# The modulation product and the attention coefficients of an adaptive-norm block: quarters of shift and scale together, or halves of each apart

**Profiler page.** One profiled execution on the slowest core, in us unless ns is written; L12 is line 12 of the kernel. 1 busy time (PEld: TensorE's weight loads), 2 busy tenths in 40 slices (PEclk: granted clock), 3 DMA queues, 4 the chain that ended last, 5 costly groups with the idle time before them and its releaser, 6 DMA issues.

```text
span 522.7 us, 6005 instructions; the slowest of 8 cores (516.1 to 522.7 us)
## 1 busy us (share of the span) xinstructions
PE 463.0 (89%) x2360; PEld 341.4 (65%) x2360; DVE 230.5 (44%) x488; ACT 179.9 (34%) x236; POOL 61.0 (12%) x120
## 2 busy tenths in 40 slices
PE   0677786657778999999999999999999999999997
PEld 0122253314445688888888887888888888888885
DVE  3889413665765233856244565223243522233100
ACT  2778754235543313333142332222332422112100
POOL 5999600000020110000000000000000000000000
PEclk9999997666778799999999999999999999999999
DMA  8999995871372018132523322253302433432200
GB/s 259 332 344 345 337 317 205 282 256 67 114 250 119 2 40 323 45 117 80 234 89 126 116 82 80 82 191 119 123 0 67 171 116 130 132 114 92 75 21 20
DMA packets 13851, 78.58 MB, mean 150 GB/s; under 512 B 1536, under 2 KB 1664, under 8 KB 10240
## 3 DMA queue, kind: packets, MB, share of 16 engines
q1 hardware_dynamic: 13824, 78.20, 43.3%
HBM read 76.10 MB, written 2.10 MB: 150 GB/s over the span
## 4 chain that ended last, share of the span: by engine, by line
PE 76%; DMA 8%; DVE 8%; ACT 5%; issue 2%; SPq 0%; POOL 0%; DVEq 0%; ACTq 0%; POOLq 0%
PE ps L969 12%; PE ps L971 12%; PE ps L970 12%; PE ps L993 8%; PE ps L996 8%; PE ps L995 7%; DMA xt<-x 7%; PE ps L929 3%; PE ps L852 2%; PE ps L843 2%; PE ps L930 2%; PE ps L922 2%; PE ps L828 2%; ACT scaled L431 1%; ACT sq L383 1%
## 5 line engine op out<-in xcount | busy, mean ns | idle before, releaser
L969 PE MATMUL ps<-x_hi,w_hi 128*128 128x512 f32 x296 | 115.4, 390 | 0.0
L971 PE MATMUL ps<-x_hi,w_lo 128*128 128x512 f32 x296 | 115.2, 389 | 0.0
L970 PE MATMUL ps<-x_lo,w_hi 128*128 128x512 f32 x296 | 115.1, 389 | 0.0
L663 DVE TENSOR_TENSOR w_lo<-w_raw,w_hi 128x1024 fp32r<-128x1024 f32 x43 | 53.6, 1255 | 71.1 <-ACT w_hi L447 70.9
L993 PE MATMUL ps<-h_hi,d_hi 128*128 128x512 f32 x176 | 68.5, 389 | 0.0
L996 PE MATMUL ps<-h_hi,d_lo 128*128 128x512 f32 x176 | 68.5, 389 | 0.0
L447 ACT CAST w_hi<-w_raw 128x1024 fp32r<-128x1024 f32 x43 | 44.9, 1051 | 68.1 <-DMA w_raw<-wgu 67.3
L995 PE MATMUL ps<-h_lo,d_hi 128*128 128x512 f32 x168 | 65.4, 389 | 0.0
L969 PEld LDWEIGHTS ps<-x_hi,w_hi 128*128 128x128 f32 x296 | 55.6, 188 | 12.3 <-issue 0.8
L970 PEld LDWEIGHTS ps<-x_lo,w_hi 128*128 128x128 f32 x296 | 55.6, 188 | 11.6
L971 PEld LDWEIGHTS ps<-x_hi,w_lo 128*128 128x128 f32 x296 | 55.6, 188 | 11.5
(11 more groups left out here) (127 smaller groups left out, 484.6 us busy)
## 6 DMA issues: line engine op xcount, KB each, us to landing
wm<-wmod SPq DMA_DIRECT2D x12, 2048.0 KB, 11.1
w_raw<-wgu SPq DMA_DIRECT2D x42, 512.0 KB, 4.6
xt<-x SPq DMA_DIRECT2D x16, 1024.0 KB, 14.5
d_raw<-wdn SPq DMA_DIRECT2D x16, 704.0 KB, 4.3
out<-x_f SPq DMA_DIRECT2D x8, 256.0 KB, 4.2
w_raw<-wgn SPq DMA_DIRECT2D x1, 512.0 KB, 4.4
const_t<-small_in SPq DMA_DIRECT2D x1, 75.5 KB, 5.2
```

What stands on the lines that cost most here:

```text
L663: v.tensor_tensor(w_lo[slot_of(m)][:], w_raw[slot_of(m)][:], w_hi[slot_of(m)][:].bitcast(F32), ALU.subtract).then_inc(w_done, 1)
L969: mm(to, hi[:, w], x_hi[:, k, :], start=k == 0, stop=False)
L970: mm(to, hi[:, w], x_lo[:, k, :], start=False, stop=False)
L971: ins = mm(to, lo[:, w], x_hi[:, k, :], start=False, stop=k == KD - 1)
```

**Old kernel.**

- time, median of 2 runs: 524.03 us (523.85 to 524.22)
- the profiled execution: 524.87 us, span 522.7 us (slowest core; cores 516.1 to 522.7)
- busy over the span: PE 463.0 us (89%), DVE 230.5 (44%), ACT 179.9 (34%), POOL 61.0 (12%)
- 60 to 90 us: PE busy 23.8 of 30, granted clock 0.89, DMA 0.78
- 90 to 120 us: PE busy 15.8 of 30, granted clock 0.54 to 0.67, DMA 0.63 to 0.94
- 120 to 150 us: PE busy 24.6 of 30, granted clock 0.59 to 0.83
- 150 to 180 us: PE busy 25.4 of 30, granted clock 0.70 to 0.96
- 200 to 522 us: PE busy 319.0 of 322, granted clock 1.00, DMA 0.30

**Task.**

```python
mod = (silu(c) @ wmod).reshape(2, 6, 1, 1024)        # c (2, 1024), wmod (1024, 6144)
sa, ca, ga, sb, cb, gb = (mod[:, i] for i in range(6))
ga, gb = (sign(g) * max(abs(g), 0.25) for g in (ga, gb))   # sign(0) is 1
h = layernorm(x) * (1 + ca) + sa                     # x (2, 2048, 1024)
# attention: for each feature l, the two batches are the two "tokens", the 2048 positions the width
q = transpose(h, (2, 0, 1))                          # (1024, 2, 2048)
prob = softmax(einsum('lnc,lmc->lnm', q, q) / sqrt(2048))
x = x + ga * (h + transpose(einsum('lnm,lmc->lnc', prob, q), (1, 2, 0)))
h = layernorm(x) * (1 + cb) + sb
x = x + gb * ((silu(h @ W_gate.T) * (h @ W_up.T)) @ W_down.T)   # W_gate, W_up (2752, 1024)
```

**Patch.** Four things. Parts 0 to 3 are now shift half 0, scale half 0, shift half 1, scale half 1, each multiplied when the engine's order comes to it; the scores are computed for halves of the features in place of quarters, their shift terms ahead of the scale's arrival, and the last gate part is loaded and multiplied in two pieces. Part 0 is multiplied right behind the sums, and the turns of the core's own x all follow the sums. The turned columns of parts 0 to 5 go to banks of their own. The coefficient `minus` of x (minus mean times inverse deviation) is computed by one VectorE instruction in place of two on GpSimd; the constant terms of the sums are spread by one small matmul and added when the turned sums are taken, in place of four matmuls of 512 columns; the raw turned pieces are copied by VectorE, the normalised ones by ScalarE. The gate takes one link of VectorE's chain less.

```diff
+    TURNED_OF = (0, 1, 4, 5, 6, 7, 7, 7, 7, 7)
     TURN_BANKS = (4, 5, 6)
     turned_stat = ps[:, TURNED, 0:KD * NSTAT]
+    turned_const = ps[:, ROWS[1], 0:NSTAT]
...
-        return ps[:, TURNED, 64 + group * NCOL * NB:64 + (group + 1) * NCOL * NB]
+        return ps[:, TURNED_OF[group], 64 + group * NCOL * NB:64 + (group + 1) * NCOL * NB]
...
+                if j == LAST_GATE:
+                    sp.dma_start(wm[PART_SLOT[j]][:, 0:KH, :], wmod[j][:, 0:KH, :]).then_inc(gate_loaded, 16)
+                    sp.dma_start(wm[PART_SLOT[j]][:, KH:KD, :], wmod[j][:, KH:KD, :]).then_inc(wm_loaded[PART_SLOT[j]], 16)
+                else:
+                    sp.dma_start(wm[PART_SLOT[j]][:], wmod[j]).then_inc(wm_loaded[PART_SLOT[j]], 16)
...
-                if i:
-                    pool.wait_ge(minus_done, i)
                 to = weigh[i % COEF_RING]
-                pool.wait_ge(mv_done, i + 1)
-                g.tensor_scalar(minus_mean[:], mv[i % STAT_RING][:, :, 0], -1.0, None, ALU.mult).then_inc(mean_turned, 1)
-                pool.wait_ge(mean_turned, i + 1)
-                pool.wait_ge(rstd_done, i + 1)
-                g.tensor_tensor(minus[:, i, :], minus_mean[:], to[:, 0:NB, 0], ALU.mult).then_inc(minus_done, 1)
+                pool.wait_ge(minus_done, i + 1)
                 g.tensor_tensor(to[:, NB, 2:3], to[:, 0, 0:1], to[:, 1, 0:1], ALU.mult).then_inc(weigh_done, 1)
-                pool.wait_ge(minus_done, i + 1)
...
-            def keep_own(to, first):
...
-                    s.copy(view, of).then_inc(own_kept, 1)
+                    view, of = own_piece(xhat_f, done)
+                    s.copy(view, of).then_inc(hat_kept, 1)
...
-            keep_own(x_f, 0)
...
-            act.wait_ge(sums_done, 1)
-            s.copy(stat_rows[:, 0, :], ps[:, SUMS[0], :]).then_inc(stats_kept, 1)
-            hat(0)
-            keep_own(x_f, PIECES)
-            hat(1)
...
-            def mix(q):
-                act.wait_ge(shifted, q + 1)
-                s.activation(prob[:, :, KQ * q:KQ * (q + 1)], score[:, :, KQ * q:KQ * (q + 1)], ACT.Exp).then_inc(exp_done, 1)
-                act.wait_ge(coef_done, q + 1)
-                for k in range(KQ * q, KQ * (q + 1)):
-                    for n in range(NB):
-                        ins = s.activation(scaled[:, k, batch(n)], xhat_f[:, k, batch(n)], ACT.Identity,
-                                           bias=coef[:, 2, n, k:k + 1], scale=coef[:, 0, n, k:k + 1])
-                    ins.then_inc(scaled_done, 1)
-
-            keep_own(xhat_f, 2 * PIECES)
+            def mix_exp(h):
+                act.wait_ge(shifted, h + 1)
+                s.activation(prob[:, :, KH * h:KH * (h + 1)], score[:, :, KH * h:KH * (h + 1)], ACT.Exp).then_inc(exp_done, 1)
+            def mix_scale(k):
+                act.wait_ge(coef_done, k // KH + 1)
+                for n in range(NB):
+                    ins = s.activation(scaled[:, k, batch(n)], xhat_f[:, k, batch(n)], ACT.Identity,
+                                       bias=coef[:, 2, n, k:k + 1], scale=coef[:, 0, n, k:k + 1])
+                ins.then_inc(scaled_done, 1)
+            act.wait_ge(cross_summed, cross_sums(NPAIR - 1))
+            s.copy(stat_rows[:, 0, :], ps[:, SUMS[0], :]).then_inc(stats_kept, 1)
             keep_rows(GROUP_A)
-            keep_own(xhat_f, 3 * PIECES)
-            for q in range(4):
-                if q:
-                    keep_rows(GROUP_A + q)
-                mix(q)
+            hat(0)
+            hat(1)
+            keep_rows(GROUP_A + 1)
+            keep_hat(RAW_PIECES)
+            keep_hat(RAW_PIECES + PIECES)
+            mix_exp(0)
+            for k in range(KH):
+                mix_scale(k)
+            keep_rows(GROUP_A + 2)
+            keep_rows(GROUP_A + 3)
+            mix_exp(1)
+            mix_scale(KH)
+            keep_rows(GROUP_GA)
+            for k in range(KH + 1, KD):
+                mix_scale(k)
...
-            keep_rows(GROUP_GA)
-            for k in range(KD // 2):
-                second_square(k)
-            keep_rows(GROUP_GA + 1)
+            second_square(0)
+            second_square(1)
+            keep_rows(LAST_GATE)
+            second_square(2)
+            second_square(3)
             w_hi_cast(0)
-            for k in range(KD // 2, KD):
+            for k in range(KH, KD):
                 second_square(k)
...
+            def minus_of(i):
+                dve.wait_ge(rstd_done, i + 1)
+                v.scalar_tensor_tensor(minus[:, i, :], mv[i % STAT_RING][:, :, 0], -1.0, weigh[i % COEF_RING][:, 0:NB, 0],
+                                       ALU.mult, ALU.mult).then_inc(minus_done, 1)
...
+            minus_of(NPAIR - 1)
...
             dve.wait_ge(minus_done, NPAIR)
             v.tensor_tensor(minus2[:], minus[:, :, 0], minus[:, :, 1], ALU.mult).then_inc(const_done, 1)
-            v.tensor_reduce(weigh_const[:, :, 0], minus[:].rearrange("p i n -> p n i"), mybir.AxisListType.X, ALU.add).then_inc(const_done, 1)
+            v.tensor_reduce(minus_sums[:, 0:NB], minus[:].rearrange("p i n -> p n i"), mybir.AxisListType.X, ALU.add).then_inc(const_done, 1)
             dve.wait_ge(const_done, 1)
-            v.tensor_reduce(weigh_const[:, 0, 1:2], minus2[:], mybir.AxisListType.X, ALU.add).then_inc(const_done, 1)
+            v.tensor_reduce(minus_sums[:, NSTAT - 1:NSTAT], minus2[:], mybir.AxisListType.X, ALU.add).then_inc(const_done, 1)
+            def keep_raw(first):
+                for done in range(first, first + PIECES):
+                    dve.wait_ge(own_turned, done + 1)
+                    view, of = own_piece(x_f, done)
+                    v.tensor_copy(view, of).then_inc(raw_kept, 1)
...
-            dve.wait_ge(sums_done, 1)
+            dve.wait_ge(cross_summed, cross_sums(NPAIR - 1))
             v.tensor_copy(stat_rows[:, 1, :], ps[:, SUMS[1], :]).then_inc(stats_kept, 1)
+            dve.wait_ge(const_spread, 1)
+            link(v.tensor_copy(const[:], turned_const))
+            keep_raw(0)
             hat(0)
+            keep_raw(PIECES)
+            hat(1)
             dve.wait_ge(stats_turned, 1)
-            link(v.tensor_copy(xs[:], turned_stat.rearrange("p (k r) -> p r k", r=NSTAT)))
-            hat(1)
...
+                mine, sign, kept = gate[:, j, :, part], gate_sign[:, j, :, part], mod[:, 3 * j + 2, :, part]
+                if j:
+                    mine, sign, kept = (ap.rearrange("p n (b c) -> p n b c", c=NCOL) for ap in (mine, sign, kept))
+                v.tensor_scalar(sign, of, 0.0, 2.0, ALU.is_ge, ALU.mult)
+                link(v.tensor_copy(kept, of))
+                v.scalar_tensor_tensor(mine, kept, -1.0, kept, ALU.mult, ALU.max)
                 link(v.tensor_scalar(sign, sign, -1.0, None, ALU.add))
-                link(v.tensor_tensor(mine, of, sign, ALU.mult))
                 link(v.scalar_tensor_tensor(mine, mine, GATE_MIN, sign, ALU.max, ALU.mult))
...
+            def shift_terms(h):
+                ks, sa, _, (w0, w1, w2, w3, w4) = of_half(h)
+                dve.wait_ge(rows_turned, GROUP_A + 2 * h + 1)
+                link(v.tensor_copy(sa, turned(GROUP_A + 2 * h).rearrange("p (c n) -> p n c", n=NB)))
                 v.tensor_tensor(w1, sa, xs[:, 0:2, ks], ALU.mult)
-                v.tensor_tensor(w3[:, 0], ca[:, 1], xs[:, 4, ks], ALU.mult)
-                v.tensor_tensor(w3[:, 1], ca[:, 1], xs[:, 1, ks], ALU.mult)
                 v.tensor_tensor(w4[:, 0], sa[:, 1], xs[:, 0, ks], ALU.mult)
                 v.tensor_scalar(w4[:, 1], sa[:, 1], float(C), None, ALU.mult)
                 link(v.tensor_tensor(w2, sa, sa, ALU.mult))
+            def scores(h):
+                ks, sa, ca, (w0, w1, w2, w3, w4) = of_half(h)
+                dve.wait_ge(rows_turned, GROUP_A + 2 * h + 2)
+                link(v.tensor_scalar(ca, turned(GROUP_A + 2 * h + 1).rearrange("p (c n) -> p n c", n=NB), 1.0, None, ALU.add))
+                v.tensor_tensor(w0, ca, xs[:, 2:4, ks], ALU.mult)
+                v.tensor_tensor(w3[:, 0], ca[:, 1], xs[:, 4, ks], ALU.mult)
+                link(v.tensor_tensor(w3[:, 1], ca[:, 1], xs[:, 1, ks], ALU.mult))
                 v.scalar_tensor_tensor(w0, w1, 2.0, w0, ALU.mult, ALU.add)
                 link(v.tensor_tensor(w3, w3, w4, ALU.add))
                 v.tensor_tensor(w0, w0, ca, ALU.mult)
...
-            dve.wait_ge(own_kept, OWN_PIECES)
-            for q in range(4):
-                take_pair(0, GROUP_A + q, q)
-                scores(q)
-                for k in range(KQ * q, KQ * (q + 1)):
-                    mix(k)
+            shift_terms(0)
+            scores(0)
+            dve.wait_ge(hat_kept, RAW_PIECES)
+            for k in range(KH):
+                mix(k)
+            shift_terms(1)
+            scores(1)
...
-                v.tensor_scalar(cb1[:, :, ks], mod[:, 4, :, ks], 1.0, None, ALU.add).then_inc(mod_b_done, 1)
-
+                v.tensor_copy(mod[:, 3, :, ks], columns[:, 0])
```

(148 more changed lines are left out.)

17 lines of the change are left out of this document (9 added, 8 removed).

**Effect.** Run time went down by 3.0%.

The kernel after takes 507.62 us (median of 9 runs) where the kernel before takes 523.81 us in the same measurement. The ratio is 0.9695, with a 95% interval from 0.9679 to 0.971: 16.2 us less, outside the predicted range of 510.5 to 519.5. Disturbed executions (one of the kernel after at 568.65 us, one of the kernel with the minus on GpSimd at 568.12, one of the kernel before at 536.59) count in no ratio, and without them the medians are 507.5 us for the kernel after, 508.3 with the minus on GpSimd, and 526.0 for the kernel before beside it.

A forecast was written before the change was run, and what follows sets the result against it. A serial loop making attention's coefficients, not TensorE, was taken as the limit between 80 and 134 us. The terms 12 - 5 + 1 + 1 gave 9 us saved, hence 515 us, range 510.5 to 519.5.

The forecast's parts named there:

- the loop: Attention's shift and scale, 80 to 134 us: a serial loop of four passes, about 8.8 us each, sets the time.
- the interleaved residuals: At the gate: interleaving the residuals, together with the shorter gate string, was to save 1 us.
- mostly wait: Where the change acts, between 80 and 134 us: TensorE is not the limit and mostly waits.
- the 5 us given back in the head: First scores need two parts and stand behind all turns of x: start near 90.5 us, not 85.4; 5 lost.
- two other terms of the head: Minus hop off GpSimd and turn of x out of the sums: together 1 us saved.
- The head's other gain: Taking the minus hop off GpSimd and the turn of x out of the sums brings 1 us.
- mostly only moved: The turn of x taken out of the sums: 1.99 us, called mostly only moved, not saved.
- Everything behind is shifted as it is: Behind the last four residuals: all work only shifts, TensorE being full from 180 us on.
- The way to the other side: Fixed ScalarE and TensorE orders add 6 to 7 us waiting per half at half clock: about 528 us; slower-by-over-2% chance 0.03.

**Why the prediction was wrong.**

**The direction and the loop were right.** The forecast put the saving in the serial passes that make attention's coefficients: four passes of 8.8 us become two, with about 8.4 us between the halves for two copies, two turns and a multiplication. It said that from the first columns of the scale to the gate's copy this saves 12 us, and 1 more the interleaved residuals behind it. From the first columns to the gate's copy the kernel before takes 34.0 us and the kernel after 21.4, so 12.6 came. From the first scaling to the last residual it is 43.3 us and 29.5 (medians over the cores), so 13.9 came where 13 were forecast. The gap between the halves measured 8.5 us. One sentence of this part was too strong: TensorE does not "mostly wait" between 80 and 134 us. It is busy for 35.2 of these 54 us in the slowest core, at a mean granted clock of 0.66.

**The main cause of the measured outcome is the halving.** With quarters put back alone, the kernel takes 517.4 us, 9.8 above that of after (9.1 above a nearly equal kernel timed beside it, 7.7 by the ratios), of the 16.2 us in all. Its passes are 8.88 us apart again, and from the first scaling to the last residual it takes 39.2 us against 29.5. A pass is a chain of small steps whose cost hardly depends on their width. VectorE's multiplication by the scale in the scores takes 164 ns on 128x4 elements before and 166 ns on 128x8 after. The whole string from the scale's columns to the first scaling takes 4.06 us for two groups of features before and 3.87 for four groups after, where the shift's terms are made ahead of it. So four chains cost about twice as much as two. The Trainium skill, page "VectorE: DVE Perf Modes", section "The TRN2 errata — SBUF-src ops pay a fixed extra latency per instruction", says that such an operation pays a fixed cost once per instruction, whatever its size; the trace agrees, with 2 ns for twice the columns. The second largest part is the gate: with its row copy behind all scalings again, and the residuals behind all mixing, the kernel takes 514.17 us, and in the trace 5.0 us more from the first scaling to the last residual. The two effects overlap and are not to be added.

**The step that failed is the 5 us given back in the head.** The forecast said that the first scores, which now need two parts and stand behind all turns of x, would start near 90.5 us instead of 85.4, less 1 us for two other terms of the head. They started at 83.4 us in the slowest core. Over the cores the first scaling came 1.2 us earlier and not 4 later. That is 5.2 of the 7.2 us by which the saving was missed (16.2 against 9). The forecast names no rows for its 5. What the runs show is best read from the end of the sums to the first scaling, where the arrival of x plays no part.

- **The second part costs 3.2 us in the old head, not 5.** With the halves and the gate's early copy put into the kernel before, this stretch grows from 18.4 to 21.6 us in the cores at full clock, and by the same 3.2 us in the cores whose clock had fallen, the slowest included (21.6 to 24.8). A multiplication and a turn of rows at 1.2 GHz would be 3.64 and 1.88 us, 5.5 in all and near the 5 of the forecast. But even in the slowest core of the kernel before, only the first part's multiplication ran at 1.2 GHz (3.64 us at 77.86). The second part's, at 85.25, took 1.93.
- **The new head takes most of that back.** In the kernel after the stretch is 19.2 us in all eight cores, 0.8 more than in the cores of before at full clock. Against the second part's work and the turn of x that moved in here (about 2.0 us) stand the copies for which TensorE waited 1.6 to 1.8 us between 68 and 76 us and no longer waits, and the spreading of the constants, which took TensorE 1.7 us behind the sums and takes 0.3. The forecast put both of these at nothing. With the old order of the head put back TensorE waits 0.8 us there again. The constants were not put back alone, so their share is read from the traces.
- **The slower cores got their clock back.** Before, three cores took 20.0 us (granted clock 0.79 between 76 and 84 us) and the slowest 21.6 (0.57), against 18.4 in the four at 1.00. After, all eight are at 1.00. In the slowest core the clock had cost 3.2 us, and the time is that of the slowest core.

Halves in place of quarters, in the new head, cost 1.0 us of this stretch (19.2 against 18.2 with quarters put back) and bring 9.8 behind it.

**The minor terms.** The head's other gain was put at 1 us. The sums do end 1.1 us earlier, but kernels that are the same up to there differ by as much. Counted from ScalarE's last square, the end of the sums comes 1.0 to 1.5 us sooner, as the first turn of x no longer stands among them. With the old order of the head alone the kernel takes 510.65 us, 3.0 us more (2.7 by the first feed-forward product); 1.6 of that is the turn among the sums, 0.2 the order behind them, 1.0 a later arrival that the order doesn't explain. The forecast called this turn "mostly only moved"; the 1.6 us are what moving it brought. No gain is shown for the minus on VectorE (508.5 us with it back on GpSimd, by the ratio not slower), nor for the engine of the raw copies (507.51 us with them back on ScalarE). "Everything behind is shifted as it is" held: from the last residual to the first feed-forward product it takes 9.1 us before and 8.6 after.

**The way to the other side did not come.** ScalarE's and TensorE's fixed orders gave no new waits of 6 to 7 us. In the slowest core the clock did stay at 0.50 from 90 to 110 us, and the forecast had priced the multiplication there at that level.

The own banks are not an extra but a condition: nothing orders VectorE's take of the shift's columns and TensorE's turn of the scale's, which went to one bank before. The Trainium skill, page "PSUM — Partial Sum Buffer", section "PSUM bank collisions raise a hardware error", says that two engines must not touch the same bank and quadrant of partitions at once, even at different addresses. No run here shows what happens otherwise.

**What to carry to other kernels.**

Where a chain of small dependent operations is run once for every piece, count the chains and not the elements: at 164 against 166 ns for twice the width, two chains cost about half of four. Look for a copy that opens the next stage and queues behind work that it doesn't need; here the gate's copy behind the scalings, together with the residuals behind the mixing, was 6.6 us by the time and 5.0 in the trace. Before a stretch of TensorE work is priced, look at the granted clock at the very place where the work will stand, and in every core, and ask whether the change takes away the waits ahead of it. And when two executions are compared, count from an event behind the loads, or 1 us of their chance goes into the result.

**What the runs showed of the hardware.**

The same program on the same chip ran the stretch from 76 to 84 us at different clocks in its cores: in the kernel before 1.00 in four, 0.79 in three and 0.57 in one, all of them 1.00 in the kernel after. With the halves put into the kernel before it is again four cores below full speed, down to 0.63. With quarters, with the old head order or with the raw copies on ScalarE, each put back alone into the kernel after, seven or eight cores of eight show 1.00 and none less than 0.99. So neither the new order nor the copies on VectorE is needed alone to hold the clock. Which of the parts is enough was not tried one by one.

The price of the lower clock can be read in one program: from the end of the sums to the first scaling the four cores at 1.00 take 18.4 us, those at 0.79 take 20.0, and the one at 0.57 takes 21.6.

Why it fell in four cores only stays open. In the slowest core TensorE was busy 6.2 of the 8 us from 68 to 76, with waits of about 1 us for copies, and the clock fell behind them. But the four cores that stayed at 1.00 were busy 6.2 to 6.4 us of the same 8. Longer waits are followed by a fall in every core: between 84 and 92 us TensorE is busy for 1.3 to 1.8 us in the kernel after, and the granted clock there is 0.71 to 0.85. The Trainium skill, page "TensorE: Matmul & The Clock Gate", section "HAM oscillation — how this bites in real kernels", describes that the waits of the array for transfers between short pieces of work bring its clock down, and the next piece starts at half speed; the trace of the kernel after agrees behind the wait from 85.1 to 91.8 us, though this wait is for a copy and not for a transfer, and the next turn of rows takes 1.87 us instead of 0.95.
